# Layer 2's recurrence: the initial states by a second scan, decays by 16-bit parts; layer 3's keys on row halves

## What was changed

- The third product of `states_of`, with the initial rows, is gone. A second VectorE scan (`carry`) runs the same decays over a tile that holds the initial value of each block's states in its first column and zeros behind (`seeded`, filled by GpSimd in `sow`). VectorE adds its result to the sums in PSUM on the way to `rec`; ScalarE's copy there is gone.
- GpSimd takes one of the two gate products, with the gates that ScalarE copies from PSUM (`g2s`); VectorE keeps the other and reads its gates from PSUM. The small product with the first decay is gone.
- The gate sums are split into three bfloat16 parts, transposed once for a half, and spread by one-pass matmuls against a 0/1 selector of 48 rows, in place of the fp32 matmuls with the identity.
- Layer 3's queries and keys take 128 partitions: the keys of the second half of the tokens and a copy of their queries lie on partitions 64 to 127.
- The tail `T1` moves from layer 2's second recurrence of batch 0 to steps 3 to 7 of layer 3 of batch 0's first half. The indirect gathers of GpSimd are spread over twice as many places.

```diff
-        init_rows = w_ew2[:].rearrange("p (l d) -> p l d", d=D)
-        init_t = sb("init_t", [P, P])
+        seeded = w_ew2[:, 0:C * NE * 4 * (L + 1)].rearrange("p (c e b t) -> p c e b t", c=C, e=NE, b=4)
+        g2s = sb("g2s", [P, C * 16])
...
+        sum3 = sb("sum3", [P, 3, C * NE], BF16)
+        sum_r = sb("sum_r", [P, C * NE])
+        sum_t = sb("sum_t", [3 * C * NE, P], BF16)
...
-        init_g = take([2, 4, NE])
-        mix = take([2, 3, 4, NE, L])
+        carried = take([2, NE, 4, L + 1])
+        mix = take([2, 2, 4, NE, L])
...
-        q3 = take([T], DK)
-        k3 = take([T], DK)
+        q3 = take([T])
+        k3 = take([T])
...
+                    def sums_turned():
+                        o = fresh("slow", "gst", g)
+                        pe.wait_ge(*at("sum3", g))
+                        nc.tensor.transpose(o[0:3 * C * NE].bitcast(BF16)[:, 0:P], sum3[:].rearrange("p a k -> p (a k)"),
+                                            identb[:]).then_inc(*step("gst", g))
+
                     def decays(c):
                         o = fresh("slow", "ga", g, c)
                         if c == 0:
-                            pe.wait_ge(*at("gsum", g))
+                            pe.wait_ge(*at("sum_t", g))
                         for e in range(NE):
-                            i = mm(o[:, cs(e)], gsum[:, c, e:e + 1].to_broadcast([P, P]), ident[:])
+                            k = c * NE + e
+                            i = mm(o[:, cs(e)], sel_p[:, k // 2, k % 2 * H3:k % 2 * H3 + 1].to_broadcast([3 * C * NE, P]),
+                                   sum_t[:])
                         i.then_inc(*step("ga", g, c))
...
                     def states_of(c):
                         o = fresh("slow", "gkv", g, c)
-                        if g == 0 and c == 0:
-                            pe.wait_ge(init_in, 16 * NE)
                         pe.wait_ge(*at("kvs", g, c))
+                        pe.wait_ge(*at("mix", g, c, 0))
                         pe.wait_ge(*at("mix", g, c, 1))
-                        pe.wait_ge(*at("mix", g, c, 2))
                         for blk in range(4):
                             n = 4 * c + blk
-                            for a in range(3):
-                                i = mm(o[:, cs(blk)], kvs[:, n % 8, a] if a < 2 else init_rows[:, g * GB + n],
-                                       mix[:, c % 2, a, blk].rearrange("p e t -> p (e t)"), start=a == 0, stop=a == 2)
+                            for a in range(2):
+                                i = mm(o[:, cs(blk)], kvs[:, n % 8, a],
+                                       mix[:, c % 2, a, blk].rearrange("p e t -> p (e t)"), start=a == 0, stop=a == 1)
                         i.then_inc(*step("gkv", g, c))
...
                     if g:
                         products(0)
                         yield
+                        sums_turned()
+                        yield
                         decays(0)
-                        yield
                         products(1)
                         yield
                         spread()
...
                         if c >= 2 or not g:
-                            decays(c)
                             if c == 0:
+                                sums_turned()
                                 spread()
-                            products(c)
+                                products(0)
+                                decays(0)
+                            else:
+                                decays(c)
+                                products(c)
...
-                        if now[1] == 0 and g == 1:
-                            advance(LATER)
...
-                            i = mm(o[:, 0:keys], q3[:, n * CT:(n + 1) * CT], k3[:, k * GT:k * GT + keys],
+                            half = slice(k * DK, (k + 1) * DK)
+                            i = mm(o[:, 0:keys], q3[half, n * CT:(n + 1) * CT], k3[half, k * GT:k * GT + keys],
                                    stop=not last)
...
+                        if now[1] == 0 and g == 0 and i in LATER:
+                            advance(LATER[i])
...
+                    def weights_out():
+                        after(("g2", g), *([("mix", 0, C - 1, 1)] if g else [("chains",)]))
+                        fn(g2s[:], psum("g2", g)[:, C * 16:2 * C * 16], ACT.Copy).then_inc(*step("g2s", g))
...
-                    def states_of(c):
-                        after(("gkv", g, c), ("chains",))
-                        n = g * GB + 4 * c
-                        fn(rec[:, 1 + n:5 + n], psum("gkv", g, c)[:].rearrange("p (b e t) -> p b e t", b=4, e=NE),
-                           ACT.Copy).then_inc(*step("rec", g, c))
-                        reached[("gkv", g, c, "read")] = reached[("rec", g, c)]
...
-                    fn(q3[:, gs(g)], psum("qk3", g)[0:DK], ACT.Copy, scale=DK ** -0.5).then_inc(*step())
-                    fn(k3[:, gs(g)], psum("qk3", g)[DK:P], ACT.Copy).then_inc(*step("k3", g))
+                    for half in range(g + 1):
+                        fn(q3[half * DK:(half + 1) * DK, gs(g)], psum("qk3", g)[0:DK], ACT.Copy,
+                           scale=DK ** -0.5).then_inc(*step())
+                    fn(k3[g * DK:(g + 1) * DK, gs(g)], psum("qk3", g)[DK:P], ACT.Copy).then_inc(*step("k3", g))
...
+                    yield
+                    sums = gsum[:].rearrange("p c e -> p (c e)")
+                    after(*([("gst", 0)] if g else []))
+                    v.tensor_copy(sum3[:, 0], sums).then_inc(*step())
+                    after()
+                    v.tensor_tensor(sum_r[:], sums, sum3[:, 0], ALU.subtract).then_inc(*step())
+                    yield
+                    after()
+                    v.tensor_copy(sum3[:, 1], sum_r[:]).then_inc(*step())
+                    after()
+                    v.tensor_tensor(sum3[:, 2], sum_r[:], sum3[:, 1], ALU.subtract).then_inc(*step("sum3", g))
...
-                        after(("abc", g, c), *([("mix", g, c - 2, 2)] if c >= 2 else [("mix", 0, c + 2, 2)] if g else []))
+                        after(("abc", g, c), *([("mix", g, c - 2, 1)] if c >= 2 else [("mix", 0, c + 2, 1)] if g else []))
                         v.tensor_tensor_scan(grown[:, c % 2].rearrange("p e b t -> p (e b t)"),
...
-                    def weigh(c, a):
-                        after(("g2", g), *([("gkv", g, c - 2)] if c >= 2 else [("gkv", 0, c + 2)] if g else []))
-                        gate_ = psum("g2", g)[:, (a * C + c) * 16:(a * C + c + 1) * 16].rearrange(
+                    def weigh(c):
+                        after(("g2s", g), *([("gkv", g, c - 2)] if c >= 2 else [("gkv", 0, c + 2)] if g else []))
+                        gate_ = psum("g2", g)[:, c * 16:(c + 1) * 16].rearrange(
                             "p (b e o) -> p b e o", b=4, o=1).to_broadcast([P, 4, NE, L])
-                        v.tensor_tensor(mix[:, c % 2, a], grown[:, c % 2, :, :, 1:L + 1].rearrange("p e b t -> p b e t"),
-                                        gate_, ALU.mult).then_inc(*step("mix", g, c, a))
-                        reached[("g2", g, "read")] = reached[("mix", g, c, a)]
+                        v.tensor_tensor(mix[:, c % 2, 0], grown[:, c % 2, :, :, 1:L + 1].rearrange("p e b t -> p b e t"),
+                                        gate_, ALU.mult).then_inc(*step("mix", g, c, 0))
+                        reached[("g2", g, "read")] = reached[("mix", g, c, 0)]
+
+                    def carry(c):
+                        after(("seeded", g))
+                        v.tensor_tensor_scan(carried[:, c % 2].rearrange("p e b t -> p (e b t)"),
+                                             abc[:, c % 2].rearrange("p e b t -> p (e b t)"),
+                                             seeded[:, c].rearrange("p e b t -> p (e b t)"),
+                                             0.0, ALU.mult, ALU.add).then_inc(*step("carried", g, c))
+
+                    def states_of(c):
+                        after(("gkv", g, c))
+                        n = g * GB + 4 * c
+                        v.tensor_tensor(rec[:, 1 + n:5 + n], psum("gkv", g, c)[:].rearrange(
+                            "p (b e t) -> p b e t", b=4, e=NE), carried[:, c % 2, :, :, 1:L + 1].rearrange("p e b t -> p b e t"),
+                            ALU.add).then_inc(*step("rec", g, c))
+                        reached[("gkv", g, c, "read")] = reached[("rec", g, c)]
                     for c in range(C):
                         grow(c)
-                        for a in range(2):
-                            weigh(c, a)
+                        carry(c)
+                        weigh(c)
+                        if c:
+                            states_of(c - 1)
                         if g and c == 0:
                             yield
                         if g and c == 2:
                             centered(3, 0)
                         if c:
                             next(side, None)
```

(63 more changed lines are left out.)

19 lines of the change are left out of this document (6 added, 13 removed), and 2 rows, old and new, of the table BESIDE.

## The computation

```python
for s, f in layers:                      # 0..3
    xn = layernorm(x); x = x + s(xn) * silu(f(xn))

def L2_attn(X):                          # H=8 heads, E=4 states, L=32, 64 wide
    G = sigmoid(einsum('ntd,hed->nhet', X, w_G) + b_G)
    A = 1 - minimum(G.sum(axis=1), 1)    # decay of a state at a token
    gK, gV = einsum('nhet,nhtd->netd', G, K), einsum('nhet,nhtd->netd', G, V)
    # tokens as (L, T/L): along T/L, y[t] = A[t] * y[t-1] + gK[t], y[-1] = init
    nK, nV = pscan(A, gK, init_K), pscan(A, gV, init_V)
    # token t attends to the L newest states of each of the E
    return softmax(Q . window(nK) / 8) . window(nV) @ w_O

def L3_attn(x):                          # one head, 64 wide, causal
    return softmax(causal(q @ k.T / 8)) @ v @ w_out.T + b_out
```

## The kernel as it stood

| quantity | value |
|---|---|
| median of three runs | 765.98 us (761.48 to 778.04) |
| the profiled execution, its own time | 770.24 us |
| span of the trace | 768.4 us |
| TensorE matmul busy | 691.9 us, 90% |
| VectorE busy | 423.0 us, 55% |
| ScalarE busy | 371.4 us, 48% |
| GpSimd busy | 185.3 us, 24% |
| mean granted TensorE clock | 0.944 of full speed |
| TensorE's share of the chain that ended last | 70% |

### Its profile

The page is one execution under the profiler, slowest core; times in us unless marked ns, Lnnn a source line. Parts: engine busy times, 40 slices in busy tenths (PEclk is TensorE's granted clock), DMA queues, the critical chain, the costliest instruction groups (busy, mean ns, idle before and its releaser), DMA issues.

```text
span 768.4 us, 12637 instructions
## 1 busy us (share of the span) xinstructions
PE 691.9 (90%) x4303; PEld 450.8 (59%) x4303; DVE 423.0 (55%) x940; ACT 371.4 (48%) x852; POOL 185.3 (24%) x189
## 2 busy tenths in 40 slices
PE   6999899977987999988898799899998998799896
PEld 2884435875755667756675545444765775645353
DVE  2826655642424635437666656745648447566654
ACT  5312675414544542566358453352467368453331
POOL 2000173062163002837214500000117314500000
PEclk9857999987997999989999999999999999999999
DMA  8800031444342331100000000000000000000000
GB/s 315 303 1 0 3 105 59 125 148 122 113 134 83 113 89 29 43 14 2 1 2 1 2 0 1 14 1 0 15 1 3 1 2 1 1 0 1 15 1 14
DMA packets 24237, 36.05 MB, mean 47 GB/s; under 512 B 2856, under 2 KB 14992, under 8 KB 23664
## 3 DMA queue, kind: packets, MB, share of 16 engines
q1 hardware_dynamic: 21200, 28.04, 11.3%
q0 software_dynamic: 2976, 7.21, 3.2%
HBM read 26.00 MB, written 9.18 MB: 46 GB/s over the span
## 4 chain that ended last, share of the span: by engine, by line
PE 70%; DVE 11%; ACT 8%; issue 5%; another core or an unknown queue 3%; POOL 2%; DMA 1%; DVEq 0%; ACTq 0%; SPq 0%; POOLq 0%
PE bank L548 66%; ACT arena L1150 6%; POOL arena L2494 1%; DVE bank L2208 1%; DVE arena L2211 1%; POOL arena L2502 1%; PE bank L911 1%; PE bank L1014 1%; DMA x<-in_x 1%; DVE arena L2340 1%; PE bank L735 1%; PE bank L844 1%; ACT rs L1150 1%; ACT sq L1150 0%
## 5 line engine op out<-in xcount | busy, mean ns | idle before, releaser
L1150 ACT ACTIVATE arena<-bank 128x512 f32<-128x512 f32 (+7 forms) x238 | 134.1, 567 | 161.7 <-PE bank L548 76.5
L548 PE MATMUL bank<-arena,w 128*128 128x512 f32 (+2 forms) x272 | 126.2, 581 | 10.8 <-ACT arena L1150 6.6
L1150 ACT ACTIVATE arena<-bank,arena 128x128 f32<-128x128 f32 (+1 forms) x244 | 87.6, 386 | 98.2 <-PE bank L548 51.7
L548 PE MATMUL bank<-arena 128*64 128x128 f32 (+6 forms) x1088 | 131.2, 329 | 1.5 <-ACT arena L1150 1.4
L548 PEld LDWEIGHTS bank<-arena 128*64 128x64 f32 (+4 forms) x1088 | 96.2, 172 | 35.3 <-issue 18.5
L548 PE MATMUL bank<-arena,work 128*128 128x128 f32 x624 | 94.9, 286 | 9.0 <-ACT arena L1150 2.9
L548 PE MATMUL bank<-xn_b,w 128*128 128x512 f32 (+1 forms) x192 | 93.0, 608 | 4.4 <-DVE arena L2340 3.1
L548 PEld LDWEIGHTS bank<-arena,work 128*128 128x128 f32 x624 | 83.2, 198 | 22.3 <-issue 16.5
L548 PEld LDWEIGHTS bank<-arena,w 128*128 128x128 f32 (+1 forms) x272 | 46.1, 190 | 50.1 <-issue 34.1
L548 PE MATMUL bank<-w_ew,arena 128*128 x368 | 53.3, 285 | 7.8 <-issue 7.5
L548 PEld LDWEIGHTS bank<-xn_b,w 128*128 128x128 f32 (+1 forms) x192 | 35.0, 192 | 42.5 <-issue 28.8
(11 more groups left out here) (215 smaller groups left out, 975.0 us busy)
## 6 DMA issues: line engine op xcount, KB each, us to landing
work<-in_ew SPq DMA_DIRECT2D x46, 256.0 KB
slots_in<-work SPq DMA_DIRECT2D x2, 1472.0 KB, 18.8
arena<-slots_in SPq DMA_DIRECT2D x10, 256.0 KB, 4.1
slots_out<-arena POOLq DMA_DIRECT2D x10, 256.0 KB, 2.8
w_ew<-in_ew SPq DMA_DIRECT2D x1, 2048.0 KB, 13.0
w<-in_p SPq DMA_DIRECT2D x1, 1840.5 KB, 10.2
w<-in_p SPq DMA_DIRECT2D x1, 1297.0 KB, 10.8
w<-in_p SPq DMA_DIRECT2D x1, 1092.0 KB
```

Of the source, the lines that this page charges most:

```text
L548: return nc.tensor.matmul(o, lhsT, rhs, start=start, stop=stop, skip_group_check=True)
L1150: return nc.scalar.activation(o, i, f, bias=bias, scale=scale, **kw)
```

## Forecast, written ahead of the run

The prediction took TensorE to bound the kernel where the change acts; of 25 to 30 us taken from it, 18 counted as gained, 766 - 18 = 748 us, range 737 to 761.

## Measured

Change in run time: -2.9%.

| | before | after |
|---|---|---|
| median of ten runs | 769.59 us (760.03 to 778.04) | 747.09 us (740.95 to 760.92) |
| ratio, with its 95% interval | | 0.9714 (0.9654 to 0.9774) |
| span of the trace | 768.4 us | 755.7 us |
| from the last expert matmuls of layer 1 to the end, in the traces | 468.24 us | 447.20 us |

The kernel became faster by 2.9%, some 22 us (17 to 27 by the interval). In the execution whose trace is shown, TensorE had a lower clock in layers 0 and 1 (0.67 of full speed from 50 to 100 us, 0.79 before), so that the work under study begins at 308.50 us in place of 300.16; the traces are therefore compared from there on, where the difference is 21.0 us.

The account below looks back on a forecast made before the run.

Parts of the forecast that it names:

- TensorE bounds the recurrence: Layer 2's recurrence: TensorE claimed as the limit, busy 30.67 of 32 us in batch 1's first half, VectorE 16.80.
- 14 us for the initial rows: Layer 2's recurrences: dropping the product with the initial rows from 64 blocks, 0.22 us of TensorE each, saves 14 us.
- 8 to 13 us for the 16-bit decays: Layer 2's recurrences: decay matmuls in 16-bit with one record each save 0.5 to 0.8 us in each of 16 quarters.
- VectorE becomes a co-limit at 4.8 us a quarter: Layer 2's recurrence: VectorE's quarter grows from 2.7 to 4.8 us with the shift, TensorE's falls from some 7 to 5.
- The scan's price: Layer 2's recurrence: the second scan added to VectorE was claimed to take 1.36 us.
- 1 to 3 us for layer 3: Layer 3's scores, 12.9 us: key halves on other rows let part overlap, saving 1 to 3 us.
- About 2 us for the moved tail: Batch 1's layer-1 tail leaves a recurrence where TensorE idles 3.3 of 42 us for layer 3: 2 us or so net.
- A net 18 of the 25 to 30 us: Whole kernel: of 25 to 30 us taken from TensorE, 18 were counted as gained time.
- The discount for VectorE: Layer 2's recurrence: VectorE as co-limit and longer starts leave 18 us gained of the 25 to 30 taken from TensorE.
- The other side: Recurrence and layer 3: VectorE's chain sets the pace, TensorE's clock falls, layer 3 pays for the tail: about 772 us; no own chance.

## Looking back

### Why the prediction was right

The cause of the gain: the recurrence of layer 2 was bound by TensorE, and the change took work off it. In batch 1's first recurrence, at full clock in both traces, TensorE's work fell from 29.14 to 23.24 us and the stage from 29.88 to 25.10. From the end of layer 1's experts to the end of the kernel the traces differ by 21.0 us, of which 2.3 lie in two attention stages whose work hardly changed and which were granted a lower clock before (0.96 beside 1.00). With the initial rows' product alone taken out of the kernel before, this time fell by 11.9 us, some 10.8 of it in the stages that hold the product; with the fp32 decays put back into the changed kernel it rose by 5.1, of which about 4 remain when a fallen clock is left out; with layer 3's row halves undone it rose by 3.7, of which 2.9 remain. Those three make some 18 us (the first was measured from the kernel before, the other two from the changed one, so that they need not add up so well). What GpSimd's changed product and the spread gathers did was not run by itself.

- *TensorE bounds the recurrence: right.* Before, 95% of the chain of waits of batch 1's first recurrence was TensorE's. Leaving out the initial rows' product cut TensorE's work there by 3.58 us and the stage by 3.57. In batch 0's first recurrence the same cut gave only 1.3 us, since TensorE then waited 1.77 us for a GpSimd product that stood behind gathers: TensorE was the limit, but not far ahead of the next one.
- *14 us for the initial rows: right in kind, and in size within what can be measured.* 64 blocks at 0.22 us make 14; measured alone 11.9 us in the traces, 9.3 us between the medians, and by the ratio 1.8% (1.1 to 2.5%) of 770 us, or 14 us.
- *8 to 13 us for the 16-bit decays: right for TensorE, too much for the time.* TensorE's share was 0.98 - 0.32 = 0.66 us a quarter, 10.6 us in all; with the fp32 decays put back the time rose by only 5.1 us, because VectorE ends last once they are gone. One attention stage ran at a granted clock of 0.96 beside 1.00 in that comparison, which cost two other kernels 1.05 and 1.56 us; without it I estimate 3.6 to 4.1 us.
- *VectorE becomes a co-limit at 4.8 us a quarter: right.* Its operations stand end to end with 4.82 us a quarter, beside 4.56 on TensorE, and the chain of waits runs through scan, scan, product and add. With the second scan left out, the chain went back to TensorE and the time fell by 3.9 us, with 20 us less work on VectorE; the two recurrences that ran at full clock with it and without it fell by 1.93 and 1.29 us.
- *The scan's price: right.* It was forecast at 1.36 us from the row of the scan before; the two scans took 1.29 and 1.26. The Trainium skill, "DVE: opcode table, instruction layouts, handler registers and perf-mode slots", section "Datapath and trigger behaviour", says that the built-in scan runs at half throughput because its feedback goes back to an earlier stage. This trace comes near it: 1.26 us for 528 elements beside 0.69 us for a product of 512, 1.8 times the time an element.
- *1 to 3 us for layer 3: right in kind, at the upper end in size.* The row halves made the second halves of layer 3 shorter by 1.60 and 1.91 us, and the second copy of the queries made batch 1's first half 0.6 us longer: 2.9 us net. The Trainium skill, "TensorEngine Tiling (Array Packing)", section "Key Properties", says that different tiles of the array can run their weight loads and matmuls in parallel. This trace agrees for two row halves: two score matmuls of 512 columns took 1.12 us on them and 1.77 on the same 64 rows.
- *About 2 us for the moved tail: not settled.* The stages from batch 0's first scores to the end of the first half of its layer 3 were longer than batch 1's, which have no tail, by 155.56 - 146.17 = 9.4 us before and by 150.25 - 142.13 = 8.1 after. The difference of 1.3 us is no larger than what the clock, granted differently in these stretches, can make. At full clock the stage of layer 3's first half grew from 42.44 to 45.62 us in batch 0, which took in the tail, and from 42.34 to 43.04 in batch 1, so that the tail costs some 2.5 us there; what its leaving gave the recurrence was not run by itself.
- *A net 18 of the 25 to 30 us: right, as far as can be measured.* From the end of layer 1's experts on, TensorE was busy for 30.1 us less, 26.8 without the two attention stages whose clock differed. The traces differ by 21.0 us, 18.8 without those two, and the ratio makes 22 (17 to 27). In the three recurrences that ran at full clock in both traces TensorE lost 16.3 us of work and the time 12.5. The discount for VectorE was meant to cover the longer starts as well; the start of batch 1's first half, from layer 3's last result to the first scan, grew only from 542.03 - 538.59 = 3.44 to 540.81 - 536.56 = 4.25 us. That the time itself came out at 747 beside a forecast of 748 owes something to chance: the forecast went from a median before of 766, which ten runs put at 769.6.
- *The other side, 772 us by a chain that idles TensorE until its clock falls: did not come.* The chain formed, but VectorE's and TensorE's quarters differ by 0.26 us, and the granted clock stayed at 1.00 in batch 1's recurrences. With the second scan left out such a fall is seen at the start of one recurrence and costs 1.5 us.

### What to carry to other kernels

Before moving work from the engine that bounds a stage to another, add up the second engine's period per step with the moved work in it: the gain ends where the two periods meet, here at 4.82 us on VectorE against 4.56 on TensorE, and of the 10.6 us that the 16-bit decays took from TensorE only about 4 became time. Check what a term is worth by leaving it out of the old kernel: a product of 0.22 us in 64 places gave 11 to 12 us before anything else was changed, and where it gave less, the trace named the next engine in line. Two matmuls over 64 rows on different row halves cost only a second copy of the operand (0.6 us on ScalarE) and overlap even in a stage where TensorE is busy for 91% of the time.

### What the runs showed that was not expected

The stages ahead of layer 2 vary between executions by nearly as much as the whole change gains. In the four kernels with the changed recurrence, whose code of layers 0 and 1 is the same, the last expert matmuls began at 289.80, 300.01, 300.81 and 308.50 us; the granted clock from 50 to 100 us was 0.90 in the first of these traces and 0.67 in the last. A change of 5 us in a later stage is lost in single times of such a kernel, and plain in the lengths of stages whose granted clock agrees. Where it does not agree, the same attention took 37.6 us at 1.00 and 38.6 to 38.8 at 0.96, so that a sum over nine stages can still be off by 1 to 2 us.

The clock can also fall at a place where it did not fall in a like execution. At the start of batch 1's first recurrence TensorE stood idle 1.56 us ahead of the first transpose both in the changed kernel and in the one without the second scan; in the first the 32 products behind it took 1.95 us, in the second 3.46, at a mean granted clock of 0.71, so that part of that stretch ran at the lower of the two levels, 1.2 GHz in place of 2.4.
